# Bias, residual and normalisation of every chunk on VectorE instead of GpSimd, with the schedule of the maxima recounted

**Profile.** One profiled execution on the slowest core, in us unless ns is written; L12 is line 12 of the kernel. 1 busy time (PEld: TensorE's weight loads), 2 busy tenths in 40 slices (PEclk: granted clock), 3 DMA queues, 4 the chain that ended last, 5 costly groups with the idle time before them and its releaser, 6 DMA issues.

```text
span 1138.4 us, 17136 instructions
## 1 busy us (share of the span) xinstructions
PE 1032.0 (91%) x5696; PEld 348.3 (31%) x5760; DVE 835.1 (73%) x1915; ACT 1043.4 (92%) x874; POOL 879.9 (77%) x729
## 2 busy tenths in 40 slices
PE   5688999999999999999999999999999999999874
PEld 3132333333333333333333333323333333333211
DVE  3877778787787787787787877877877877777400
ACT  2088999999999999999999999999999999999994
POOL 6565786977978877978869779788778797686674
PEclk9599999999999999999999999999999999999997
DMA  7792851737634554627516376345556275233000
GB/s 187 201 281 43 202 145 33 185 68 192 161 75 133 103 168 138 173 56 185 152 52 183 68 195 161 57 150 104 160 143 173 56 175 136 66 61 67 7 10 9
DMA packets 216743, 139.81 MB, mean 123 GB/s; under 512 B 197360, under 2 KB 198512, under 8 KB 216656
## 3 DMA queue, kind: packets, MB, share of 16 engines
q1 hardware_dynamic: 214112, 137.44, 48.2%
q10 hardware_dynamic: 2544, 1.29, 0.5%
HBM read 78.28 MB, written 3.07 MB: 71 GB/s over the span
## 4 chain that ended last, share of the span: by engine, by line
PE 38%; issue 19%; ACT 17%; DVE 13%; POOL 11%; ACTq 1%; DMA 1%; DVEq 0%; POOLq 0%
ACT exps L590 13%; PE turn L838 12%; PE scores L935 10%; PE attended L863 10%; DVE masked_out L623 7%; POOL exps L432 6%; PE scores L933 5%; ACT exps L547 3%; DVE masked_out L610 2%; POOL normed L494 2%; POOL mask L425 2%; DVE masked_out L632 2%; DVE shift_rows L668 1%; PE turn L798 1%; POOL rstd L489 1%
## 5 line engine op out<-in xcount | busy, mean ns | idle before, releaser
L432 POOL TENSOR_TENSOR exps<-exps,mask_t 128x1024 f32<-128x1024 f32 (+3 forms) x248 | 518.5, 2093 | 197.4 <-ACT exps L590 190.5
L590 ACT ACTIVATE exps<-scores 128x1024 f32<-128x1024 f32 (+3 forms) x576 | 553.8, 1015 | 45.4 <-PE scores L935 43.7
L547 ACT ACTIVATE exps<-exps 128x2048 f32<-128x2048 f32 (+3 forms) x288 | 543.4, 1887 | 6.2 <-POOL exps L432 1.9
L623 DVE CUSTOM_DVE_ANT_0 masked_out<-turn,mask 128x1024 bf16<-128x1024 f32 (+1 forms) x368 | 449.9, 1223 | 121.0 <-PE turn L838 109.7
L935 PE MATMUL scores<-q_stack,k_stack 108*128 108x512 bf16 (+3 forms) x1152 | 392.4, 376 | 20.2 <-ACT exps L590 11.7
L838 PE MATMUL turn<-k_stack,q_stack 96*128 96x512 bf16 (+1 forms) x1128 | 362.0, 383 | 40.3 <-DVE halves L623 17.7
L863 PE MATMUL attended<-exps,values 128*32 128x512 f32 (+3 forms) x2304 | 303.6, 597 | 2.2 <-ACT exps L547 2.2
L632 DVE CUSTOM_DVE_ANT_0 masked_out<-turn,mask 128x476 bf16<-128x476 f32 (+1 forms) x368 | 239.3, 650 | 51.2 <-PE turn L838 46.4
L933 PE MATMUL scores<-mask_t,eye_b 128*128 128x512 bf16 (+3 forms) x592 | 222.0, 375 | 7.0 <-ACT exps L590 7.0
L838 PEld LDWEIGHTS turn<-k_stack,q_stack 96*128 96x128 bf16 (+1 forms) x1128 | 95.9, 100 | 320.2 <-DVE halves L623 116.9
L935 PEld LDWEIGHTS scores<-q_stack,k_stack 108*128 108x128 bf16 (+1 forms) x1152 | 108.1, 100 | 178.7 <-ACT exps L590 66.5
(11 more groups left out here) (83 smaller groups left out, 369.2 us busy)
## 6 DMA issues: line engine op xcount, KB each, us to landing
adj_in<-in_adj_dram SPq DMA_DIRECT2D x88, 750.0 KB, 5.8
q_stack<-part SPq DMA_DIRECT2D x192, 46.9 KB, 2.1
k_stack<-part SPq DMA_DIRECT2D x168, 46.9 KB, 2.1
adj_in<-in_adj_dram SPq DMA_DIRECT2D x8, 468.8 KB
x_in<-in_x_dram SPq DMA_DIRECT2D x8, 352.0 KB
residual<-in_x_dram SPq DMA_DIRECT2D x16, 128.0 KB
out_dram<-normed SPq DMA_DIRECT2D x16, 128.0 KB
mask_t<-mask SPq DMA_TRANSPOSE x96, 4.2
```

Source lines behind the costliest of these rows:

```text
L432: gp.tensor_tensor(exps[m, g % EXPS, :, 0:n], exps[m, g % EXPS, :, 0:n], mask_t[m, k % 2, mt, 0:n].rearrange("m (a n) -> m a n", a=1).to_b ...
L547: act.activation(both, both, ACT.Exp, scale=SCALE).then_inc(probs_ready, 1)
L590: act.activation(exps[m, g % EXPS, :, 0:width(k)], scores[m, g % 2, :, 0:width(k)], ACT.Prelu, alpha=SLOPE).then_inc(leaky_by_act, 1)
L623: ve.tensor_tensor_reduce(out=masked_out[n, 0, 0:2 * CHUNK], in0=wide[n, :, :].rearrange("n b m -> n (b m)"), in1=mask[n, k % 2, t, 0:2 * ...
```

**Starting point.**

| what | us |
|---|---|
| profiled execution, own time | 1140.28 |
| its span | 1138.4 |
| PE (TensorE) busy | 1032.0 (91%) |
| ACT (ScalarE) busy | 1043.4 (92%) |
| POOL (GpSimd) busy | 879.9 (77%) |
| DVE (VectorE) busy | 835.1 (73%) |
| ACT idle from 100 to 1080 us, put down to scores of PE (L935) | 18.5 in 28 waits |
| the same, put down to GpSimd's mask add (L432) | 1.8 in 8 waits |
| `top<-halves` (L643), VectorE, 16 columns, x23: min, median, max | 0.175, 0.955, 1.293 |
| `stats<-hidden` (L714), VectorE, 64 columns, median | 0.209 |
| `halves<-turn,mask` maxima on VectorE, wide (L623) and narrow (L632), mean | 1.223, 0.650 |
| last chunk: `hidden` by L474 starts, `normed` by L494 starts | 1128.37, 1133.63 |

**Task.**

```python
feats   = einsum('bnf,hfo->bhno', x, kernel)                  # 4 heads x 16
scores  = (x Wself_h) . (x Wother_h)^T                        # hbnm, 1500 x 1500 a head
masked  = leaky_relu(adj * scores, 0.2) / 4  (+ -1e9 where adj == 0)
attn    = softmax(masked, axis=-1) * (adj != 0)
h       = relu(einsum('bhnm,bhmo->bhno', attn, feats) + bias) # heads side by side: 64 columns
y       = x + h
out     = (y - mean(y)) / sqrt(var(y) + 1e-5)                 # over the 64 columns
```

**Modification.**

`add_residual` and the last part of `norm` are issued by VectorE instead of GpSimd; the rectifier and the residual become one instruction, so three operations on 128x256 become two. GpSimd keeps the reciprocal root in `make_rstd`, at step 21 instead of 23. VectorE issues the residual in slot 16 and the norm in slot 35 of the next chunk, and the count of its work takes these in, with 8 instead of 12 for the statistics; that moves maxima to other slots.

```diff
@@ the count of VectorE's work
-        STATISTICS_AT = 29
+        RESIDUAL_AT, STATISTICS_AT, NORM_AT = 16, 29, 35
...
-        VE_WORK_AT = {SUMS_AT: 7, FINISH_AT + 1: 10, SHIFTS_AT: 7, STATISTICS_AT: 12}
+        VE_WORK_AT = {SUMS_AT: 7, FINISH_AT + 1: 10, SHIFTS_AT: 7, RESIDUAL_AT: 9, STATISTICS_AT: 8,
+                      NORM_AT: 6}
@@ GpSimd
-            MASK_AT, RESIDUAL_AT, NORM_AT, SHIFT_AT, SPLIT_AT = (1, 3, 5, 7), 13, 23, 17, 11
+            MASK_AT, NORM_AT, SHIFT_AT, SPLIT_AT = (1, 3, 5, 7), 21, 17, 11
...
-            def add_residual(k):
...
-            def norm(k):
+            def make_rstd(k):
                 gp.wait_ge(stats_ready, k + 1)
                 gp.tensor_scalar(var_eps[:, :], moments[:, :, 1], EPS, 1.0, ALU.add, ALU.mult).then_inc(rstd_step, 1)
                 gp.wait_ge(rstd_step, 2 * k + 1)
                 gp.tensor_tensor(rstd[:, :], var_eps[:, :], minus_half[:, :], ALU.pow).then_inc(rstd_step, 1)
...
-            add_residual(CHUNKS - 1)
-            norm(CHUNKS - 1)
+            make_rstd(CHUNKS - 1)
@@ VectorE
+            def add_residual(k):
+                if k == 0:
+                    ve.wait_ge(bias_in, 16)
+                ve.wait_ge(narrow_read, use_no["finish", k])
+                ve.tensor_tensor(hidden[:, :, :], hidden[:, :, :],
+                                 bias_row[:, :].rearrange("p (a f) -> p a f", a=1).to_broadcast([TILE, CT, F]),
+                                 ALU.add).then_inc(hidden_step, 1)
+                ve.wait_ge(hidden_step, k + 1)
+                ve.wait_ge(residual_landed, 16 * chunk_loads(k))
+                ve.scalar_tensor_tensor(hidden[:, :, :], hidden[:, :, :], 0.0, residual[:, :, :], ALU.max, ALU.add
+                                        ).then_inc(hidden_ready, 1)
+
+            def norm(k):
+                ve.wait_ge(rstd_step, 2 * k + 2)
+                if k > 0:
+                    ve.wait_ge(out_landed, 16 * chunk_loads(k - 1))
+                for t in range(CT):
+                    last = ve.tensor_scalar(normed[:, t, :], hidden[:, t, :], moments[:, t, 0:1], rstd[:, t:t + 1],
+                                            ALU.subtract, ALU.mult)
+                last.then_inc(normed_ready, 1)
+
...
+                    if slot == RESIDUAL_AT and k > 0:
+                        add_residual(k - 1)
                     if slot == STATISTICS_AT and k > 0:
                         statistics(k - 1)
+                    if slot == NORM_AT and k > 0:
+                        norm(k - 1)
             empty_attended(CHUNKS - 1)
             finish(CHUNKS - 1)
+            add_residual(CHUNKS - 1)
             statistics(CHUNKS - 1)
+            norm(CHUNKS - 1)
```

More of the change, by code:

```diff
@@ L489, in norm @@
                 gp.tensor_tensor(rstd[:, :], var_eps[:, :], minus_half[:, :], ALU.pow).then_inc(rstd_step, 1)
[L490 to L496, removed]
             copy_own_head(0)
@@ L517, in _ @@
                         make_mask(k + 2, MASK_AT.index(u))
-                    if u == RESIDUAL_AT and k > 0:
-                        add_residual(k - 1)
                     if u == NORM_AT and k > 0:
-                        norm(k - 1)
+                        make_rstd(k - 1)
                     if u == SHIFT_AT and k + 1 < CHUNKS:
```

**Effect.** Run time went up by 3.1%.

The kernel after the change takes 1176.97 us (median of 4 runs, 1175.96 to 1178.73), the kernel before 1142.15 us on the same chip: a ratio of 1.0308 (95% interval 1.0288 to 1.0327), 34.8 us slower. The profiled execution has a span of 1173.9 us instead of 1138.4.

What follows compares the result with a forecast made beforehand. The prediction took ScalarE to bound the kernel in the steady stretch. From 1142.1 us it subtracted 3.4 for a shorter end and added 2.4 for blocking left over by the buffers: 1141.1 us, range 1135.5 to 1151.

Steps and rivals of the forecast that it cites:

- ScalarE bounds the kernel, and freeing GpSimd gives nothing.: Steady stretch: ScalarE busy 956.7 of 980 us, its waits for GpSimd's mask adds only 1.8 us; credited almost nothing.
- The end becomes 3.4 us shorter.: End of the last chunk: residual operations and norm move from GpSimd to faster VectorE, about 1.7 + 1.7 = 3.4 us saved.
- The recounted slots make room for that.: In the other 23 chunks, the new count fits VectorE's added 0.85 + 0.6 = 1.45 us each.
- VectorE's operations with two inputs in SBUF are blocked behind GpSimd.: Bias add and residual, amid dense GpSimd mask adds, were expected to be blocked 1 to 2 us a chunk.
- The two score buffers absorb most of it: Score buffers between TensorE and ScalarE hide most VectorE blocking, leaving 0.1 us a chunk, 2.4 us in all.
- The strongest way to slower: Blocked VectorE stalls TensorE beyond its buffers: 0.6 us of ScalarE idle a chunk, 14.4 us, giving 1153 us.

**Why the prediction was wrong.**

I forecast 1141.1 us, with 1135.5 to 1151 as the range and 0.32 for slower. Measured were 1176.97 us, 34.8 us above the kernel before. The main cause of that is two waits of TensorE, each of which leaves ScalarE without scores. A graph has three chunks, and a chunk 36 slots, the places between the score steps where TensorE makes a product for VectorE in the tile `turn`. A count of VectorE's work decides in which slots the wide and narrow row maxima stand. The new count puts one wide maximum right ahead of another product in `turn`, and VectorE's bias add is blocked behind a long GpSimd instruction. In the trace of the kernel after, ScalarE waits 22.4 us at the first place (0.9 us before) and 20.1 us at the second (none before), against a growth of its idle time by 40.8 us in all. With the new count alone and no work moved the kernel took 1162.15 us, 21.1 us more than before. In the kernel after, with nothing changed but GpSimd's 3.11 us subtraction cut in four, it took 1159.61 us, 17.4 us less. The two and the shorter end make 21.1 + 17.4 - 3.3 = 35.2 us, close to the 34.8 measured. That sum is no proof of shares, since the amounts change with the order in which the two are taken, as told below.

- **ScalarE bounds the kernel, and freeing GpSimd gives nothing.** Right. GpSimd's busy time fell from 879.9 to 768.1 us, and ScalarE's idle time ahead of the exponentials from 6.2 to 0.0 us. That was all there was to win. ScalarE's idle time ahead of the rectifiers rose from 45.4 to 92.4 us.
- **The end becomes 3.4 us shorter.** Right in total: from the start of the last division to the end of the span it took 10.5 us before and 7.3 us after (3.3 less, by 1127.86 to 1138.4 and 1166.65 to 1173.9). The two operations on 128x256 took 0.42 us each as estimated. The four norms took 0.98 us, not 0.6: the shortest of 64 columns took 0.30 us.
- **"The recounted slots make room for that."** This step failed, and it was about half of the miss. I took the count as an allowance and never worked out where the maxima land. In the second and third chunks of a graph it put a wide maximum into slot 14, just ahead of the product of slot 15 (the values of the next graph, or the transposed inputs `x_t` of a later one). In a second chunk TensorE waits 1.03 us until VectorE has read the maximum, then makes the values for 1.56 us, and ScalarE's two score buffers run dry for 1.72 us. Ahead of `x_t` in a third chunk ScalarE's gap is 0.99 us with the count alone and 1.45 in the kernel after. With that one maximum moved from slot 14 to 17, and the count otherwise new, the kernel with no work moved took 1146.28 us instead of 1162.15. Only where the moved work was blocked longest did the new count save time: with the old count the kernel after took 1186.87 us.
- **VectorE's operations with two inputs in SBUF are blocked behind GpSimd.** The mechanism was right, read from one row in which a 0.18 us operation took 1.05 us. The size, 1 to 2 us a chunk, held only as a mean: the bias add took 1.48 us on average, 1.06 more than the 0.42 it takes alone. I overlooked that the residual's slot meets the 3.11 us subtraction in six chunks, the first ones of a graph. There the bias add of 0.42 us took 3.36 us and ended 0.28 us after the subtraction. The Trainium skill, page "SBUF — State Buffer", section "Who interferes with whom", says that such an instruction and a GpSimd instruction that reads SBUF exclude each other, and whichever comes second is held until the first is done. The timeline agrees: 634.87 against 634.90 us for the starts, 637.98 against 638.26 for the ends. It agrees with the division too, which has one input in PSUM and took 0.42 us in all 24 chunks, in most of them with a GpSimd instruction beside it. The norm, which reads one tensor and two scalars per partition, was held as well, and I had not counted that: one of 64 columns took 2.00 us where a mask add of 1.99 us had started 0.03 us before it.
- **"The two score buffers absorb most of it"**, 2.4 us in all. This failed, and it was the other half: 20.1 us. They absorb 1 us at the maxima, not the 2.9 us by which the bias add is held in six chunks. In one of these TensorE waited 1.72 and 0.77 us, then its granted clock fell from 1.00 to 0.56, so that two score matmuls took 1.03 instead of 0.60 us, and ScalarE waited 3.16 us. In two of the six the clock stayed at 1.00, and ScalarE still waited 1.6 us. With the subtraction in pieces the clock stayed at 1.00 and only a gap of 0.48 us was left.
- **The strongest way to slower**, a blocked VectorE at 0.6 us a chunk and 1153 us, named a real cause but spread it evenly. It came as 2.9 us in six chunks (17.4 us in all, near the 14.4 by luck), and the slots came on top.

What stays open: the amounts depend on each other. The new count costs 21.1 us with no work moved, costs 5.1 us with the work moved and the subtraction in pieces (1159.61 against 1154.52), and saves 9.9 us with the work moved and the subtraction whole (1176.97 against 1186.87). In the last pair the old count lets the residual start 0.05 us behind a mask add, so that it is blocked right after the bias add was. ScalarE then waits 5.85 us in such a first chunk, while a single block of 2.1 to 2.2 us in the second and third chunks of the same run left it a gap of 0.28 to 0.38 us right behind.

And with both causes treated the kernel still took 1148.92 us, 7.5 us above the one before although its end is shorter. Of that, 4.9 us was already there in the kernel with the new count, slot 14 cleared and no work moved; which of the other moved maxima it comes from was not taken apart. For the rest the trace points at short blocks. In six first chunks a gap of 0.48 us stands behind a bias add held by one piece of the subtraction (2.9 us in all), and in six second chunks one of 0.38 us behind a bias add held 1.9 us by a mask add (2.3 us in all). In the third chunks the bias add was not held, and from their first rectifier to that of the next chunk they took 41.4 us with the moved work against 42.1 without it, which gives no sign that plain load on VectorE costs anything there. No run took the short blocks away alone, so this is read from the trace and not shown.

**What to carry to other kernels.**

When a schedule is computed from a table of costs, an edit of the table is a change of its own: print the old and the new order and look for two uses of one buffer that now stand side by side. Before moving an elementwise operation from GpSimd to VectorE, list GpSimd's longest instructions near its new place: with two inputs in SBUF it may have to wait for any of them, and cutting the long one into pieces bounds the wait. Do not price blocks by their sum: two score buffers hid all but 0.3 to 0.4 us of a single block of 2.1 us, while a block of 3.4 us cost 2.1 us and more, and two blocks of 2.6 and 2.4 us in a row cost over 6. A long stall can bring a lower clock with it.

**What the runs showed of the hardware that was not expected.**

- A stall can cost TensorE more than its length, and not each time. After 0.88 us of work in 3 us the granted clock was 0.56 over the next 3.5 us; at the same place of another chunk, after 0.82 us of work in 3 us, it stayed at 1.00. In the run with the move and the old count it was 0.74 over 4 us with 0.58 us of work, and 0.50 over the 4 us after that, though TensorE was busy 3.48 of them.
- GpSimd lets a waiting VectorE in between its own instructions: with the subtraction in four pieces the bias add took 1.17 us and the residual 1.02 us within the same 3.90 us of pieces, each held for about one piece.
- Small operations on VectorE differ in time by kind: at 64 columns the statistic took 0.209 us and the norm, with two per-partition scalars, 0.30 us, while 128x256 with two tensor inputs took 0.42.
